# A table of edges prepared in pieces of 128 partitions by 97 edges instead of 125 by 100, with the setup reordered and the gathers paced anew

**Profiler page.** How to read it: one execution, slowest core, us unless ns; L and a number is a source line. 1 busy time by engine, 2 the same in 40 slices (tenths; PEclk the granted TensorE clock), 3 DMA queues, 4 the chain that set the end, 5 groups by cost and what they waited for, 6 DMA issues and landing times.

```text
span 3034.3 us, 33003 instructions
## 1 busy us (share of the span) xinstructions
PE 1998.5 (66%) x6500; PEld 797.8 (26%) x6501; DVE 2397.0 (79%) x4773; ACT 757.7 (25%) x1167; POOL 1190.3 (39%) x1017
## 2 busy tenths in 40 slices
PE   0000578888888878886668820466629888787797
PEld 0000233333333333332223310122202222222243
DVE  3531799999999999996669969988889998787800
ACT  2211233333333333332223300233300111121212
POOL 4827677777777777765545400000000000000000
PEclk9999999999999999997889965799969999899878
DMA  3334233333333333321211110466500000000000
GB/s 126 136 111 151 46 64 62 63 72 63 63 62 63 70 59 67 63 61 42 48 44 61 58 68 0 132 184 187 182 24 4 1 1 0 0 0 0 0 1 3
DMA packets 198157, 185.25 MB, mean 61 GB/s; under 512 B 142595, under 2 KB 155730, under 8 KB 196939
## 3 DMA queue, kind: packets, MB, share of 16 engines
q1 hardware_dynamic: 156454, 110.06, 13.4%
q0 software_dynamic: 36816, 41.66, 7.4%
q10 hardware_dynamic: 4832, 33.00, 2.7%
HBM read 107.19 MB, written 78.14 MB: 61 GB/s over the span
## 4 chain that ended last, share of the span: by engine, by line
POOL 26%; PE 23%; issue 20%; DVE 13%; DMA 12%; SPq 4%; DVEq 1%; ACT 1%; POOLq 0%; ACTq 0%
POOL h_stage L532 21%; PE quad L789 12%; DMA md<-group_sums 4%; PE quad L827 3%; DMA edge_rows<-h_stage 3%; SPq L370 3%; POOL blk_f L578 2%; DMA h_stage<-in_x,src_ring 2%; DVE mt L1312 2%; PE bank L757 2%; DVE hot_key L1410 2%; DVE em L1240 2%; PE bank L690 1%; PE quad L785 1%; DVE hot_lo L1409 1%
## 5 line engine op out<-in xcount | busy, mean ns | idle before, releaser
L532 POOL DMA_INDIRECT h_stage<-in_x,src_ring x784 | 900.7, 1149 | 260.7 <-issue 234.7
L690 PE MATMUL bank<-em,identf 128*128 128x512 f32 x1776 | 914.5, 619 | 90.1 <-ACT spb L933 88.1
L1240 DVE TENSOR_TENSOR em<-quad,blk_f 128x1024 f32<-128x1024 f32 x444 | 525.2, 1212 | 142.9 <-PE quad L680 96.1
L789 PE MATMUL quad<-hot_key,hot_lo 128*128 128x500 bf16 x1260 | 459.8, 399 | 31.2 <-DVE hot_key L1410 1.3
L1410 DVE TENSOR_SCALAR hot_key<-iota_key,key_s 128x500 bf16<-128x500 f16 x1260 | 428.8, 340 | 0.0
L690 PEld LDWEIGHTS bank<-em,identf 128*128 128x128 f32 x1776 | 320.3, 195 | 348.5 <-issue 248.3
L1409 DVE TENSOR_SCALAR hot_lo<-iota_lo,lo_s 128x128 bf16<-128x128 f16 x1260 | 307.3, 244 | 74.8 <-PE quad L789 74.1
L680 PE MATMUL quad<-wst,eft 100*128 100x512 bf16 x888 | 267.7, 406 | 35.2 <-DVE em L1240 35.1
L922 ACT ACTIVATE em<-em 128x1024 f32<-128x1024 f32 x222 | 231.3, 1055 | 151.4 <-DVE em L1285 144.6
L1248 DVE TENSOR_TENSOR em<-em 128x1024 f32<-128x1024 f32 x222 | 269.0, 1212 | 0.0
L1285 DVE TENSOR_TENSOR em<-em,spb 128x1024 f32<-128x1024 f32 x222 | 260.5, 1211 | 0.0
(11 more groups left out here) (265 smaller groups left out, 1806.1 us busy)
## 6 DMA issues: line engine op xcount, KB each, us to landing
md<-group_sums SPq DMA_DIRECT2D x136, 384.0 KB, 3.0
group_sums<-spb SPq DMA_DIRECT2D x111, 384.0 KB
edge_rows<-rows_f ACTq DMA_DIRECT2D x8, 3222.7 KB
h_stage<-in_x,src_ring POOLq DMA_INDIRECT x784, 2.5
ef_in<-in_edge_attr ACTq DMA_DIRECT2D x8, 781.2 KB
edge_rows<-h_stage SPq DMA_DIRECT2D x97, 64.0 KB, 4.1
fence<-fence_d SPq DMA_DIRECT2D x1, 3840.2 KB, 11.2
blk_f<-edge_rows,est_i POOLq DMA_INDIRECT x97, 3.5
```

The costliest lines, as they stand in the source:

```text
L532: pool.indirect_dma_start(h_stage[:, k, j, :], None, x, bass.IndirectOffsetOnAxis(ap=src_ring[:, c % 2, n % HCH, j:j + 1], axis=0)).then_i ...
L690: mm = pe.matmul(bank[5][:, :], identf[:, :], em[:, b, j, :, :, :].rearrange("p i a o -> p (i a o)"), start=(j == 0), stop=(j == G - 1))
L789: pe.matmul(bank[b % 4][:, 0:CW], hot_lo[:, q, :], hot_key[:, q, :], start=False, stop=False).then_inc(hot_used, 1)
L1240: dve.tensor_tensor(em[:, b, 2 * q:2 * q + 2, :, :, :].rearrange("p j i a o -> p j i (a o)"), quad[:, 2 * q % 4:2 * q % 4 + 2, :].rearrang ...
```

**Old kernel.**

| What | Value |
| --- | --- |
| median of 3 runs | 3039.78 us (3038.83 to 3042.57) |
| span of the profiled execution | 3034.3 us |
| row arithmetic of the setup on VectorE | 125.51 to 158.58 us |
| first fetch of level 1 | 330.81 us |
| chain that ended last, gathers by GpSimd (L532) | 21% of the span |
| chain, counting products of the convolutions (L789) | 12% |
| chain, writes of blocks into the table: waiting for DMA / issuing on SyncE (L370) | 3% / 3% |
| GpSimd gathers, 784 | 900.7 us busy, mean 1149 ns, 260.7 us idle ahead of them |
| DMA issues of the table's pieces | 8 of 3222.7 KB |

**Computes.**

```python
w_m = (efeat @ W_msg + b_msg).reshape(E, 16, 16)
w_a = (efeat @ W_attn + b_attn).reshape(E, 16, 16)
h_src = feat[src][:, :, None]
e1, e2 = w_m * h_src, w_a * h_src
ex = jnp.exp(e2 - segment_max(e2, dst)[dst])
attn = ex / segment_sum(ex, dst)[dst]
ft = segment_sum(e1 * attn, dst).sum(axis=1)
x = layernorm(x + ft)
# then two convolutions h = relu(((1 + eps) * h + segment_sum(h[src], dst)) @ wa + ba) @ wb + bb
x = layernorm(x + log_softmax(h))
```

**Modification.** The pieces of the table are cut anew: 8 full pieces of 128 partitions by 97 edges and a ninth of the remaining 672 edges, as 112 partitions by 6. The two first loads of edge features are issued before those of the sources. VectorE makes five pieces instead of three ahead of the search and computes `units_ready` and `scatter_ready` before the step tables; SyncE writes 2 blocks instead of 5 ahead of the node rows that follow `row_ready`; GpSimd collects 2 blocks instead of 6 ahead of its fill work, which now waits for `start_ready`, and 4 after it. 7 blocks instead of 9 are collected in the setup, and the other 91 are spread over 94 tiles.

```diff
-HPRE = 9
+HPRE = 7
 HSTEPS = 96
-PREP = 8
-PP = 125
-PC = E // PP // PREP
+HPACE = 94
+PC = 97
+PREP = E // (P * PC) + 1
+PLAST = 6
...
-        ef_in = sb("ef_in", [PP, 2, PC, F], F32, setup)
+        ef_in = sb("ef_in", [P, 2, PC, F], F32, setup)
...
-            return min(NBLK, HPRE + 89 * t // 96)
+            return min(NBLK, HPRE + (NBLK - HPRE) * t // HPACE)
+
+        def prep_shape(c):
+
+            return (P, PC) if c < PREP - 1 else ((E - (PREP - 1) * P * PC) // PLAST, PLAST)
+
+        def prep_rows(c, table):
+
+            p, n = prep_shape(c)
+            first = c * P * PC
+            return table[first:first + p * n, :].rearrange("(p e) r -> p (e r)", p=p)
...
# SyncE
-            for n in range(5):
+            for n in range(2):
                 keep_h(n)
             sp.wait_ge(row_ready, 1)
...
-            for n in range(5, 6):
+            for n in range(2, 5):
                 keep_h(n)
             sp.wait_ge(scattered, 16 * NT)
...
-            for n in range(6, 7):
-                keep_h(n)
...
-            for n in range(8, HPRE):
+            for n in range(5, HPRE):
                 keep_h(n)
...
# GpSimd
-            for n in range(6):
+            for n in range(2):
                 collect(n)
-            pool.wait_ge(row_ready, 1)
+            pool.wait_ge(start_ready, 1)
...
+            for n in range(2, 6):
+                collect(n)
             pool.wait_ge(scatter_ready, 1)
...
# ScalarE
-                act.dma_start(rows_v[:, c], rows_f[:, b, :, :].rearrange("p e r -> p (e r)")).then_inc(rows_out[b], 16)
-
-            for c in range(5):
+                act.dma_start(prep_rows(c, edge_rows), rows_f[0:p, b, 0:n, :].rearrange("p e r -> p (e r)")).then_inc(rows_out[b], 16)
+
+            for c in range(6):
                 raise_rows(c)
...
# VectorE
-            for c in range(3):
+            for c in range(5):
                 split_rows(c)
 
             dve.wait_ge(search_in, 16 * NT)
...
-            split_rows(3)
+            split_rows(5)
 
             dve.wait_ge(row_in, 32)
...
-            split_rows(4)
 
             dve.wait_ge(fill_ready, 3)
```

More of the change, by code:

```diff
@@ L68 @@
 NB = len(BLOCKS)
-assert NBLK <= HSTEPS + 2 and HSTEPS <= 3 * LOOPS[0] and GROUPS <= S and PP * PC * PREP == E and NW % WG == 0 and NW * WIN == NP
+assert NBLK <= HSTEPS + 2 and HSTEPS <= 3 * LOOPS[0] and GROUPS <= S and (E - (PREP - 1) * P * PC) % PLAST == 0 and NW % WG == 0 and NW * WIN == NP
 def ge(eng, sema, value):
@@ L130, in program @@
         r_i = sb("r_i", [1, NP], I32, setup)
-        ef_in = sb("ef_in", [PP, 2, PC, F], F32, setup)
-        resid = sb("resid", [PP, PC, F], F32, setup)
-        rows_f = sb("rows_f", [PP, 2, PC, WORDS], F32, setup)
+        ef_in = sb("ef_in", [P, 2, PC, F], F32, setup)
+        resid = sb("resid", [P, PC, F], F32, setup)
+        rows_f = sb("rows_f", [P, 2, PC, WORDS], F32, setup)
         rows = rows_f[:, :, :, :].bitcast(BF16)
@@ L298, in blocks_by, with rows_stored @@
         def blocks_by(t):
-            return min(NBLK, HPRE + 89 * t // 96)
+            return min(NBLK, HPRE + (NBLK - HPRE) * t // HPACE)
[5 more added lines that the diff above has]
+            return table[first:first + p * n, :].rearrange("(p e) r -> p (e r)", p=p)
+        def rows_stored(eng, c):
+            eng.wait_ge(rows_out[c % 2], 16 * (c // 2 + 1))
         def load_src(eng, c):
@@ L366, in keep_h @@
                 first, past = n * HBLK, min((n + 1) * HBLK, E)
-                for c in range(first * PREP // E, (past - 1) * PREP // E + 1):
-                    sp.wait_ge(rows_out[c % 2], 16 * (c // 2 + 1))
+                for c in range(first // (P * PC), (past - 1) // (P * PC) + 1):
+                    rows_stored(sp, c)
                 with nc.allow_non_contiguous_dma(reason="the 16 numbers of a source at the end of each edge's row"):
@@ L404, in _ @@
             sp.dma_start(own_p[:, :], owner_d[0:S].rearrange("(t p) -> t p", p=P)).then_inc(owner_in, 16)
-            for n in range(7, 8):
-                keep_h(n)
             sp.wait_ge(fence_ready, 1)
@@ L862, in _, with load_edges @@
         def _(act):
-            ef_v = ef.rearrange("(c p e) f -> p c (e f)", p=PP, c=PREP)
-            rows_v = edge_rows[0:E, :].rearrange("(c p e) r -> p c (e r)", p=PP, c=PREP)
+            def load_edges(c):
+                p, n = prep_shape(c)
+                act.dma_start(ef_in[0:p, c % 2, 0:n, :].rearrange("p e f -> p (e f)"), prep_rows(c, ef)).then_inc(ef_ld[c % 2], 16)
+            for c in range(2):
+                load_edges(c)
             for c in range(2):
                 load_src(act, c)
-            for c in range(2):
-                act.dma_start(ef_in[:, c, :, :].rearrange("p e f -> p (e f)"), ef_v[:, c]).then_inc(ef_ld[c], 16)
             act.wait_ge(pre_fill, 3)
@@ L873, in raise_rows @@
                 b = c % 2
+                p, n = prep_shape(c)
                 act.wait_ge(ef_ld[b], 16 * (c // 2 + 1))
                 ge(act, rows_out[b], 16 * (c // 2))
-                act.activation(rows[:, b, :, 0:3 * F].rearrange("p e (k f) -> p e k f", k=3),
-                               ef_in[:, b, :, :].unsqueeze(2).to_broadcast([PP, PC, 3, F]), ACT.Copy).then_inc(rows_high, 1)
+                act.activation(rows[0:p, b, 0:n, 0:3 * F].rearrange("p e (k f) -> p e k f", k=3),
+                               ef_in[0:p, b, 0:n, :].unsqueeze(2).to_broadcast([p, n, 3, F]), ACT.Copy).then_inc(rows_high, 1)
                 act.wait_ge(rows_resid, c + 1)
-                act.activation(rows[:, b, :, 3 * F:5 * F].rearrange("p e (k f) -> p e k f", k=2),
-                               resid[:, :, :].unsqueeze(2).to_broadcast([PP, PC, 2, F]), ACT.Copy).then_inc(rows_mid, 1)
+                act.activation(rows[0:p, b, 0:n, 3 * F:5 * F].rearrange("p e (k f) -> p e k f", k=2),
+                               resid[0:p, 0:n, :].unsqueeze(2).to_broadcast([p, n, 2, F]), ACT.Copy).then_inc(rows_mid, 1)
                 if c + 2 < PREP:
                     act.wait_ge(rows_high, c + 1)
-                    act.dma_start(ef_in[:, b, :, :].rearrange("p e f -> p (e f)"), ef_v[:, c + 2]).then_inc(ef_ld[b], 16)
+                    load_edges(c + 2)
                 act.wait_ge(rows_done, c + 1)
-                act.dma_start(rows_v[:, c], rows_f[:, b, :, :].rearrange("p e r -> p (e r)")).then_inc(rows_out[b], 16)
-            for c in range(5):
+                act.dma_start(prep_rows(c, edge_rows), rows_f[0:p, b, 0:n, :].rearrange("p e r -> p (e r)")).then_inc(rows_out[b], 16)
+            for c in range(6):
                 raise_rows(c)
@@ L894, in _ @@
             act.dma_start(wf[F:F + 1, :, 1, :], b_msg.rearrange("(a i o) -> a i o", a=1, i=F)).then_inc(w_in, 16)
-            for c in range(5, PREP):
+            for c in range(6, PREP):
                 raise_rows(c)
@@ L1069, in split_rows @@
                 ge(dve, rows_done, c)
-                dve.tensor_tensor(resid[:, :, :], ef_in[:, b, :, :], rows[:, b, :, 0:F], ALU.subtract).then_inc(rows_resid, 1)
+                dve.tensor_tensor(resid[0:p, 0:n, :], ef_in[0:p, b, 0:n, :], rows[0:p, b, 0:n, 0:F], ALU.subtract).then_inc(rows_resid, 1)
                 dve.wait_ge(rows_mid, c + 1)
-                dve.tensor_tensor(rows[:, b, :, 5 * F:6 * F], resid[:, :, :], rows[:, b, :, 3 * F:4 * F],
+                dve.tensor_tensor(rows[0:p, b, 0:n, 5 * F:6 * F], resid[0:p, 0:n, :], rows[0:p, b, 0:n, 3 * F:4 * F],
                                   ALU.subtract).then_inc(rows_done, 1)
-            for c in range(3):
+            for c in range(5):
                 split_rows(c)
@@ L1159, in _ @@
             dve.tensor_copy(slot_i[:, :], nmv[:, 1, :]).then_inc(scatter_ready, 1)
+            split_rows(6)
+            link(dve.tensor_copy(kt_f[:, :], r_i[0:1, 0:NT]))
+            link(dve.tensor_copy(last_tile[:, :], kt_f[:, NT - 1:NT]))
+            link(dve.tensor_tensor(kt_f[:, :], kt_f[:, :], kst[:, 0:NT], ALU.add))
+            link(dve.tensor_tensor(kcmp[:, :, :], kt_f[:, :].unsqueeze(1).to_broadcast([1, STEPS, NT]),
+                                   kst[:, :].unsqueeze(2).to_broadcast([1, STEPS, NT]), ALU.is_lt))
+            link(dve.tensor_reduce(kwin[:, :], kcmp[:, :, :], AX.X, ALU.add))
+            link(dve.tensor_copy(step_win[:, :], kwin[:, :]))
+            link(dve.tensor_tensor(kst[:, :], kst[:, :], kwin[:, :], ALU.subtract))
+            link(dve.tensor_scalar(kst[:, :], kst[:, :], last_tile[:, 0:1], None, ALU.min))
+            link(dve.tensor_copy(step_tile[:, :], kst[:, :]))
+            dve.tensor_scalar(kwin[:, :], kwin[:, :], float(P), None, ALU.mult).then_inc(wk_ready, 1)
             dve.wait_ge(w_in, 64)
@@ L1166, in _ @@
             dve.tensor_tensor(wh[:, 2, :], wall, wh[:, 1, :], ALU.subtract).then_inc(w_split, 1)
-            for c in range(5, PREP):
-                split_rows(c)
+            split_rows(7)
+            split_rows(8)
             dve.wait_ge(wk_bcast, 1)
@@ L1223, in _ @@
```

(4 more changed lines are left out.)

**Outcome.** New time over old: 0.9577, so faster.

The changed kernel takes 2912.93 us (median of 4 runs, 2909.58 to 2916.65) against 3041.18 us before (4 runs beside it, 3038.83 to 3044.99): a ratio of 0.9577, 95% interval 0.9564 to 0.9591. The profiled span went from 3034.3 to 2910.0 us, 124.3 us less.

| Mark, us | before | after | difference |
| --- | --- | --- | --- |
| first fetch of level 1 | 330.81 | 252.28 | -78.5 |
| from there to the load of `fence` that ends level 1 | 1442.2 | 1400.8 | -41.4 |
| from there to the end | 1261.3 | 1256.9 | -4.3 |

A forecast was written before the change was run, and what follows sets the result against it. The setup was taken as bound by the stores of the table's pieces, level 1 by GpSimd until its blocks are in. About -77 and -24 us sum to -101, so 2939 us; predicted 2940 us, range 2905 to 2985.

The forecast's parts named there:

- The stores: Setup: stores of 125 partitions fall on some 5 of 16 engines; with 128, 3.2 MB takes about 9 us, no longer a limit.
- The setup: Stretch up to 330.81 us, bound by the stores of the table's pieces; about -77 us, then bound by GpSimd's scatters and fetches.
- Moving SyncE's writes of blocks behind the node rows: Setup, SyncE: two block writes of 37.64 and 40.16 us move behind the node rows, engines free; worth 48 us.
- Search and start rows: Setup: they land earlier, but two more pieces stand ahead of the search on VectorE; 8 us net.
- The edge lists: Setup: they landed 27.33 us after the last issue; unblocked, 6 us is taken, worth 21 us.
- Level 1: Stage after the setup, bound by GpSimd until its blocks are in; about -24 us.
- The first two terms: Level 1: two blocks moved in from the setup, +23 us; waits for block writes nearly all removed, about -70 us.
- waits for block writes: End of level 1: 12 fetches waited 67.0 us; a lead of two blocks removes nearly all, about -70 us with the wait behind.
- two more blocks: Level 1, GpSimd: two blocks move in from the setup at 11.5 us each; +23 us.
- two tiles more run at VectorE's pace: Level 1: two tiles run at VectorE's 11.41 us a tile instead of in the gathering stretch; +23 us.

**Why the prediction was right, and where its terms were off.**

The kernel became faster mainly because the pieces of its table are stored from 128 partitions instead of 125. With 125 partitions, or with 124, and all else of the change kept, the kernel took 2992.08 and 3084.15 us instead of 2912.93; with the pieces of 128 partitions alone it took 2980.47 us, 56 us less than before. Two more things take part: the pacing of the gathers in level 1, and the order of the setup, which pays only with the fast stores. 2940 us with a range of 2905 to 2985 was predicted; the measured 2912.93 us lies in the range, 27 us under the forecast, and some 17 of these 27 us come from level 1, where a term was counted twice.

**The stores: right.** A DMA share of 0.36 at 131 GB/s was read as a store that runs on some 5 of 16 engines, and 128 partitions were to take all. Measured where stores run: 413 GB/s at a share of 1.02 with 128 partitions, 135 GB/s at 0.32 with 125, 102 GB/s at 0.25 with 124, and 16 or more, 5 and 4 packets moving at a time for at least 96% of these stretches. A store of 128 partitions was to take about 9 us; the packets of the fourth moved from 74.1 to 83.2 us. The Trainium skill, "DMA: Bandwidth & Descriptors", section "Why a DMA increments its semaphore by 16 and not by 1", states that a DMA runs on the largest number of engines up to 16 that divides the slowest dimension of both its sides. By that rule it would be 16, 5 and 4 engines, and the three shares agree.

**The setup: the sum right, three of its terms not.** The setup was to become 77 us shorter, and became 78.5 us shorter. Moving SyncE's writes of blocks behind the node rows, which it issues once VectorE's row arithmetic has ended, was to give 48 us; from that end to GpSimd's first scatter it gave 57.9 - 32.4 = 25.5 us. The first scatter, before and after:

```profile
216.50 1.09 POOL L556 DMA_INDIRECT group_table<-pay,slot_i  x1 [32.56 <-DVE slot_i L1159]
```

```profile
167.96 1.01 POOL L569 DMA_INDIRECT group_table<-pay,slot_i  x1 [0.30 <-issue]
```

The node rows were indeed issued at once (at 135.58 us, with the row arithmetic ended at 135.55), and what the scatters need was there at 142 us, but GpSimd was still gathering blocks until 167.96 us. Search and start rows, landing earlier, were to gain 8 us net of two more pieces ahead of them; the row arithmetic began at 102.42 instead of 125.51 us, 23.1 us earlier. The edge lists gained 24.2 us, where 21 was predicted; the scatters and fetches before them, taken as unchanged, 6.2 us. The errors cancel, so that the sum came out is luck.

**Shape and order together.** The shape alone moved the first fetch from 330.81 to 277.88 us, and the order with pacing and 125 partitions to 335.95 us. Both gave 252.28 us. On slow stores the new order costs 5 us, since more pieces stand ahead of the search; on fast ones it brings 25.6 us. Of these, 13.4 us had been won when GpSimd had issued its last edge list (at 229.79 instead of 243.20 us); the other 12.2 us come behind it, where GpSimd gathers one block instead of three before the first fetch. The two blocks that moved to level 1 cost 27.9 us of GpSimd there. No run keeps 9 blocks in the setup with the new order and a pacing that keeps the lead, so whether moving them paid is not shown.

**Level 1: the direction right, the gain too small.** Level 1 was to become 24 us shorter, and became 41.4 us shorter. The first two terms hold: waits for block writes were to fall by 70 us and two more blocks to cost 23; the waits fell by 76.4 us (71.8 ahead of the fetches and 4.6 ahead of a small copy), the 16 gathers cost 27.9 us, and the stretch up to the fetch of tile 97 (counted from 0), behind the last block, went from 1241.7 to 1193.8 us, 47.9 us less. This fetch, before and after:

```profile
1572.54 1.66 POOL L578 DMA_INDIRECT blk_f<-edge_rows,estc  x1 [0.97 <-DVE em L1240]
```

```profile
1446.09 1.83 POOL L591 DMA_INDIRECT blk_f<-edge_rows,estc  x1 [10.10 <-DVE em L1258]
```

The step that failed is "two tiles more run at VectorE's pace", put at +23 us: from the fetch of tile 97 to the end of level 1 it was 200.5 us before and 207.0 after, +6.5. The first two terms as measured, 27.9 - 76.4 = -48.5 us, already make up the 47.9 us of the stretch in which the two tiles lie: GpSimd's time for blocks and fetches covers them, and the prediction counted them twice.

**The pacing.** Spreading the same 91 blocks over 96 tiles instead of 94 took 3001.80 us: 19 fetches waited 105.3 us in sum, and level 1 grew by 96 us. Two tiles of slack in the schedule decide, since a fetch with no block in hand waits, 5.5 us on average here, until the block just gathered has been written.

**The rest.** The stages behind level 1 are untouched and differ by 4.3 us between the two profiled runs; no run isolates that.

**What to carry to other kernels.**

Choose the partition count of a bulk transfer by its divisors and not by how full the tile is: here 128 x 97 with a small ninth piece (2912.93 us) beat the even 125 x 100 (2992.08 us), and 124 x 100 was the worst (3084.15 us). A DMA share near a fraction of sixteenths while somebody waits for a transfer is the sign to look for. Where one engine prefetches for itself, count the lead at the end of the schedule, and price a producer's stretch once: its blocks and the tiles without blocks share the same time.

**What the runs showed of the hardware that was not expected.**

A small transfer can wait for a big one on few engines to end. With the new order and stores of 125 partitions SyncE issued a row of 12.5 KB at 217.84 us. A store's packets ran until 236.1 us, the packets of this row and of one issued just before it moved at 236.8 and 237.4 us, and the row took 20.88 us. In the kernel before, the same row was issued at 208.04 us, when a store had just ended, at 207.0 us, and took 3.24 us, also with 125 partitions. In SyncE's queue two block writes stood ahead of the row; during the store 210 packets of 64 bytes moved on that queue in 24 us, against 1436 in the 5 us behind the store's end in the kernel before. SyncE's own wait for the row was 19.2 us in the first case and 1.5 us in the changed kernel (total us, times, longest us):

```profile
SPq L403 <- DMA slot_row_d<-r_c: 1.5, 1, 1.5
```

The edge lists fit this. In the kernel before the last one took 27.33 us and landed 3 us after the last store's end at 307.5 us. In the changed kernel it took 3.13 us, and with the new order on stores of 125 partitions, which had ended 10 us before its issue, 3.16 us.

A rate of 413 GB/s at a full share gives 26 GB/s for each engine; 135 / 5 = 27 and 102 / 4 = 25.5 show that one engine's rate hardly depended on how many worked.
